# Layer 0's attention: the output steps' additions between the low parts of the next step

**Profile.** How to read it: one execution, slowest core, us unless ns; L and a number is a source line. 1 busy time by engine, 2 the same in 40 slices (tenths; PEclk the granted TensorE clock), 3 DMA queues, 4 the chain that set the end, 5 groups by cost and what they waited for, 6 DMA issues and landing times.

```text
span 2268.3 us, 39262 instructions
## 1 busy us (share of the span) xinstructions
PE 2050.0 (90%) x14719; PEld 1653.9 (73%) x14719; DVE 1058.2 (47%) x2393; ACT 909.9 (40%) x1740; POOL 501.5 (22%) x358
## 2 busy tenths in 40 slices
PE   7989999877997889978789999999988999799996
PEld 6967776875456778764577777999978999655553
DVE  5556666653123356688536666333334555411111
ACT  3356666332223445576635544422244222211221
POOL 3323331312433111000311110233231110022332
PEclk9999999998998999988899999999989999899998
DMA  3200000236544111121100000322120000589995
GB/s 122 78 14 28 26 28 29 87 114 246 89 81 146 43 66 65 68 120 41 56 20 31 27 14 2 85 61 65 55 74 23 27 26 1 181 266 313 315 326 138
DMA packets 91368, 203.91 MB, mean 90 GB/s; under 512 B 9195, under 2 KB 14415, under 8 KB 89071
## 3 DMA queue, kind: packets, MB, share of 16 engines
q1 hardware_dynamic: 79790, 175.06, 23.5%
q0 software_dynamic: 11424, 26.75, 5.6%
HBM read 184.08 MB, written 21.43 MB: 91 GB/s over the span
## 4 chain that ended last, share of the span: by engine, by line
PE 67%; DMA 11%; DVE 10%; ACT 5%; issue 5%; POOL 1%; SPq 0%; DVEq 0%; ACTq 0%; POOLq 0%
PE psum L106 15%; PE psum L109 14%; PE psum L107 14%; DMA l3f_sum_dram<-l3f_y,l3f_rows 9%; PE psum L900 3%; PE psum L3496 3%; PE psum L3464 2%; PE psum L2690 2%; PE psum L3482 2%; PE psum L926 1%; PE psum L2113 1%; PE psum L2340 1%; DVE l2x_highest L2195 1%; PE psum L2705 1%; PE psum L2918 1%
## 5 line engine op out<-in xcount | busy, mean ns | idle before, releaser
L1534 PE MATMUL psum<-l3f_gate_up,l3f_x_turned 128*128 128x352 f32 x496 | 154.9, 466 | 0.8 <-ACT l3f_x_turned L1593 0.8
L1534 PEld LDWEIGHTS psum<-l3f_gate_up,l3f_x_turned 128*128 128x128 f32 x496 | 93.3, 193 | 48.5 <-issue 2.5
L2154 ACT ACTIVATE l2x_probs<-psum,l2x_shift 100x361 f32<-100x361 f32 x128 | 65.0, 560 | 97.3 <-DVE l2x_shift L2199 95.9
L1809 POOL TENSOR_TENSOR l2x_ctx_lo<-l2x_ctx_raw,l2x_ctx_hi 128x1448 fp32r<-128x1448 f32 x8 | 26.3, 3292 | 327.6 <-ACT l2x_ctx_hi L1817 327.5
L3635 ACT ACTIVATE l0x_probs<-l0x_probs,l0x_lowest 100x361 f32<-100x361 f32 x128 | 75.2, 588 | 42.6 <-DVE l0x_lowest L3799 42.6
L1509 POOL DMA_INDIRECT l3f_sum_dram<-l3f_y,l3f_rows x31 | 49.2, 1587 | 185.4 <-DMA l3f_sum_dram<-l3f_y,l3f_rows 155.6
L106 PE MATMUL psum<-xn_hi,l2f_w_gu_hi 128*128 128x400 f32 x256 | 88.6, 346 | 1.6 <-DVE xn_lo L192 1.3
L107 PE MATMUL psum<-xn_lo,l2f_w_gu_hi 128*128 128x400 f32 x256 | 87.9, 343 | 0.0
L1619 DVE TENSOR_TENSOR l3f_h<-l3f_silu,psum 128x352 f32<-128x352 f32 x31 | 16.2, 521 | 152.7 <-ACT l3f_silu L1606 139.3
L1560 PE MATMUL psum<-l3f_down,l3f_h_turned 128*128 128x512 f32 x186 | 85.1, 593 | 0.8 <-DVE l3f_h_turned L1625 0.8
L2369 ACT ACTIVATE ln_squares<-l1x_clipped,l1x_key_shift,l1x_key_scale 128x400 f32<-128x400 f32 (+1 forms) x96 | 62.3, 712 | 53.4 <-DVE l1x_clipped L2408 53.4
(11 more groups left out here) (534 smaller groups left out, 6129.3 us busy)
## 6 DMA issues: line engine op xcount, KB each, us to landing
l3f_gate_up<-in_slabs_dram SPq DMA_DIRECT2D x31, 1280.0 KB, 8.0
l3f_down<-in_slabs_dram SPq DMA_DIRECT2D x31, 512.0 KB
l0x_w_raw<-in_slabs_dram SPq DMA_DIRECT2D x52, 256.0 KB, 2.6
l0f_weights<-in_slabs_dram SPq DMA_DIRECT2D x8, 1536.0 KB
l1x_piece<-in_bit_w_dram SPq DMA_DIRECT2D x8, 1024.0 KB, 6.7
l1f_raw<-in_bit_w_dram SPq DMA_DIRECT2D x8, 1024.0 KB, 8.8
l2f_raw_gu<-in_slabs_dram SPq DMA_DIRECT2D x32, 256.0 KB, 2.6
l3f_down<-in_slabs_dram SPq DMA_DIRECT2D x31, 192.0 KB
```

What stands on the lines that cost most here:

```text
L1534: mm = pe.matmul(c.psum[:, bank + x, 0:self.INNER], self.x_turned[:, t % 2, k, :], self.gate_up[:, q, at:at + self.INNER], start=k == 0, s ...
L2154: act.activation(self.probs[:, m % 2, g, :], c.psum[0:S, g, 0:C], ACT.Exp, bias=self.shift[:, g:g + 1], scale=self.SCALE).then_inc(self.s( ...
```

**Old kernel.**

| what | us |
|---|---|
| time, median of 3 (2266.43 to 2267.66) | 2267.41 |
| span of the profiled execution | 2268.3 |
| TensorE matmuls busy | 2050.0 |
| VectorE busy | 1058.2 |
| ScalarE busy | 909.9 |
| GpSimd busy | 501.5 |
| 390 to 480 us: TensorE / VectorE / ScalarE / GpSimd busy, of 90 | 79.58 / 55.73 / 30.96 / 26.45 |
| granted TensorE clock, 390 to 480 us | 1.00 |

**Reference program.**

```python
kv_c = kv @ W_kvc                                   # 361 keys, 128 latent columns
q_c = q @ W_dq
...
v = (kv_c @ W_uv).reshape(b, lk, H, HD)             # 16 heads of 128
...
attn = jax.nn.softmax(scores, axis=-1)
out = jnp.einsum('bhqk,bkhd->bqhd', attn, v).reshape(b, lq, H * HD)
return out @ W_o
...
x = x + _L0_xattn_ref(_layernorm(x, axis=-1), ...)
```

**Change tried.** In the seven steps that have a next one, VectorE used to do the next step's three subtractions and then the four additions of this step. Now it does the fused weights' subtraction, the addition of unit 0, the first output's low part, the addition of unit 1, the second output's low part, and the additions of units 2 and 3. The operations, their operands and their waits are the same.

```diff
-        def split_output(j, q):
-            self.low_fused(c, dve, j, q)
-            for x in range(2):
-                self.low_output(c, dve, j, q, x)
+        def added(j, m):
+            dve.wait_ge(self.s("out_units"), j * 4 + m + 1)
+            if not isinstance(j, int) or j:
+                dve.wait_ge(self.s("added"), j * 4 + m - 3)
+            into = c.residual[:, m, :].rearrange("p (h t) -> p h t", h=2)
+            dve.tensor_tensor(into, into, c.psum[:, 2 * (m % 2):2 * (m % 2) + 2, 0:HALF], ALU.add).then_inc(
+                self.s("added"), 1)
 
         def out(j, q, more):
-            if more:
-                split_output(j + 1, 1 - q)
             if not more:
                 return tail_dve(dve, c.norms[self.index + 1], last_added)
-            for m in range(KD):
-                dve.wait_ge(self.s("out_units"), j * 4 + m + 1)
-                if not isinstance(j, int) or j:
-                    dve.wait_ge(self.s("added"), j * 4 + m - 3)
-                into = c.residual[:, m, :].rearrange("p (h t) -> p h t", h=2)
-                dve.tensor_tensor(into, into, c.psum[:, 2 * (m % 2):2 * (m % 2) + 2, 0:HALF], ALU.add).then_inc(
-                    self.s("added"), 1)
+            self.low_fused(c, dve, j + 1, 1 - q)
+            added(j, 0)
+            self.low_output(c, dve, j + 1, 1 - q, 0)
+            added(j, 1)
+            self.low_output(c, dve, j + 1, 1 - q, 1)
+            added(j, 2)
+            added(j, 3)
```

**Effect.** Change in run time: -0.38%.

The kernel with the change takes 2257.95 us in the median of 5 runs (2256.62 to 2263.46), the kernel before 2267.62 us (2266.43 to 2269.87) beside it: 9.67 us less, a ratio of 0.9962 with a 95% interval of 0.9949 to 0.9974. The span of the profiled execution fell from 2268.3 to 2254.7 us; matmuls are busy 2052.1 us (2050.0 before), VectorE 1058.6 (1058.2), GpSimd 505.4 (501.5). The work is the same; waiting went.

The account below looks back on a forecast made before the run. The prediction took TensorE to bound layer 0's output loop, broken by one wait per step for VectorE's addition. Removing seven waits gave 2267.4 - 10.4 = 2257.0 us, range 2254.5 to 2261.0.

Parts of the forecast that it names:

- The sum, 10.4 us off out of seven waits of 1.54 us: Layer 0's output loop: weight loads idle 10.8 us over seven steps, 1.54 us each; 10.4 us taken off.
- the matmuls' 9.7: Layer 0's output loop: matmuls waited 9.7 us in eight waits for the addition, the last step's wait staying.
- The wait as a matter of order alone: Layer 0's output step: unit 2 waits while VectorE does subtractions, two low outputs taking 2.43 us, before adding unit 0.
- The schedule forecast for a step: Layer 0's output step: first addition about 456.3 to 457.3 us, second ending 459.5, second low output about 460.7.
- Slower through the later low output, stretched by GpSimd: Layer 0's output loop: TensorE waits for it at each step's start, 0.5 us more over seven steps, 2271 us; slower 0.02.
- What follows moves with the loop's end: After layer 0's output loop: next stage's norm and weights start from its end and move with it, giving 2257.0 us.

**Why the prediction was right.**

**The main cause.** TensorE no longer waits for a PSUM bank pair. Of four output units in a step, the third uses the banks of the first, and VectorE emptied those only after three subtractions for the next step. With the addition of the first unit ahead of the two low outputs, and that of the second between them, a step takes 10.11 us in place of 11.66, and seven steps 71.13 in place of 81.52. That it is this wait and not VectorE's order as such was shown by a kernel that kept the old order and gave the third unit a bank pair of its own: 10.12 us per step, and 2259.97 against 2268.08 us in time.

**The sum, 10.4 us off out of seven waits of 1.54 us: right in total, in part by luck.** The loop gave back 10.39 us, and the median time 9.67, so 2257.95 us stands against 2257.0 forecast. Seven times 1.54 is the 10.8 us for which the weight loads stood idle; the step from there to 10.4 was a choice between that and the matmuls' 9.7 without a working, and single executions of the kernel after lie further apart (2256.62 to 2263.46) than the forecast and the median do. In the step of the kernel before whose wait ends at 459.56 us the loads stood idle for 1.60 us, and a step became 1.55 us shorter. The equal share of each step was not right either: six steps became about 1.55 us shorter and the seventh 1.04. In the seventh GpSimd has no weights left to subtract, and VectorE's two low outputs take 1.89 us in place of 2.44.

**The wait as a matter of order alone: incomplete.** The prediction took the 2.43 us of the two low outputs (the subtractions of the next step's two outputs) as their length. Alone they take 1.89. With GpSimd's weight subtractions left out and the old order kept, a step took 11.08 us (one run, six steps alike to 0.2 us): so of the 1.55 us lost per step, 0.97 (11.08 - 10.11) was the order and 0.58 (11.66 - 11.08) the collision with GpSimd. The sum didn't suffer, since it took the whole wait from the trace.

**The schedule forecast for a step: right.** Counted from the first unit's start, the first addition was forecast from 2.5 to 3.5 us and ran from 2.45 to 3.44 (449.77 and 450.76, the unit having begun at 447.32); the second low output was to end at 6.9 us and ended at 6.72, over three microseconds before the next step's first unit.

**Slower through the later low output, stretched by GpSimd: it did not come.** The stretching is real, but there was room for it. Where the room is less, it costs most of the gain: with the first addition alone moved ahead, the two low outputs back to back took 3.34 us, the second unit's addition came late for the fourth unit, and a step took 11.35 us (2265.35 us in time, with an interval for the ratio that reaches 1.0001). With GpSimd's subtractions then left out, it took 10.11. So both moved additions are needed as long as GpSimd works beside them.

**What follows moves with the loop's end: right within the spread.** In the two profiled executions the loop's last addition ends 9.03 us earlier (the loop, 10.39 us shorter, also began 1.36 us later), the first SiLU of the last stage starts 9.6 us earlier, and the span ends 13.6 us earlier. So 4 us arise inside that last stage, which the change doesn't touch; why it was shorter is not shown. Before, and after:

```profile
L1606 ACT ACTIVATE l3f_silu<-psum x31: 464/464/467, 1990.4 to 2241.8; 128x352 f32<-128x352 f32 x31
```

```profile
L1606 ACT ACTIVATE l3f_silu<-psum x31: 464/464/468, 1980.8 to 2228.3; 128x352 f32<-128x352 f32 x31
```

From its first to its last SiLU that stage took 251.4 us and then 247.5. Single executions of the kernel before range from 2260.99 to 2273.32 us, more than the whole gain, so that what lies between 9.67 and 10.39 us can't be told apart from this spread.

**What to carry to other kernels.**

When a matmul waits for a PSUM bank, look at what the emptying engine does between the bank's last matmul and the emptying, and put work that is wanted only a step later behind it; a further bank pair, where one is free, does the same. If GpSimd is working at that time, what VectorE's two-input work on SBUF takes depends on which of GpSimd's instructions it meets: the two low outputs took 2.43 us back to back where the first began before GpSimd, 3.34 where both met it, and with one addition between them 2.53 in the kernel after (1.36 and 1.17), but 2.88 where the first output's low part went ahead of the first addition (0.98 and 1.90). So spreading them is no rule by itself. Take an operation's length alone from a step in which the other engine rests, and its length after a reordering from a trace of the new order. A neighbour may pay: GpSimd's three subtractions grew from 4.09 to 4.75 us per step and now end at 455.20, 0.85 us before TensorE begins the product that needs them at 456.05; before the change it was 3.06 us (464.04 - 460.98). So a further shortening of the step could meet them next; no run here went that far.

**What the runs showed of the hardware.**

VectorE's subtraction of an 800-column output, with both inputs in SBUF, takes 0.98 us alone and up to 2.08 us beside GpSimd's subtractions; GpSimd's, of 512 columns, takes 1.28 us at its shortest in these loops and 2.04 in the steps of the kernel after. VectorE's additions, which read one input from PSUM, stay at 0.97 to 0.99 us in every kernel, whatever GpSimd does. The two take turns and do not share. One step with the first addition alone moved ahead, an instruction to a row:

```profile
434.32 0.74 POOL L3250 TENSOR_TENSOR l0x_w_lo<-l0x_w_raw,l0x_w_hi 128x256 fp32r<-128x256 f32 x1 [6.63 <-ACT l0x_w_hi L3625]
434.58 1.34 DVE L3847 TENSOR_TENSOR l0x_o_lo<-l0x_q_latent,l0x_o_hi 128x800 fp32r<-128x800 f32 x1
435.02 2.04 POOL L3250 TENSOR_TENSOR l0x_w_lo<-l0x_w_raw,l0x_w_hi 128x512 fp32r<-128x512 f32 x1
435.84 2.08 DVE L3847 TENSOR_TENSOR l0x_o_lo<-l0x_q_latent,l0x_o_hi 128x800 fp32r<-128x800 f32 x1
437.03 2.02 POOL L3250 TENSOR_TENSOR l0x_w_lo<-l0x_w_raw,l0x_w_hi 128x512 fp32r<-128x512 f32 x1
```

They end in turn, at 435.06, 435.92, 437.06, 437.92 and 439.05: VectorE's 0.86 us behind the GpSimd subtraction it met, GpSimd's 1.14 and 1.13 us behind VectorE's, each a little less than its length alone. In the five traces with GpSimd's subtractions, every low output of the seven steps that took longer than alone ended 0.84 to 0.86 us behind the subtraction that ended during it, and every 512-column subtraction that took longer than alone 1.12 to 1.17 us behind a low output. So the operation that comes second loses about what is left of the other.

The Trainium skill, SBUF — State Buffer, section "SBUF: two separate sides", says that VectorE and GpSimd have a pair of ports in common that one instruction holds to its end, a VectorE instruction with two SBUF inputs among them; the trace agrees, with 0.97 to 0.99 us for the operation that reads one input from PSUM, up to 2.08 for the one that reads both from SBUF, and ends that follow each other by one operation's length.
